# Row sums finished on TensorE, stages of the second hop and of the masked layer moved between blocks

### Which function is being tuned?

```python
# layer 0
outer = 0.01 * sum(h * (adj @ h), axis=1);  f = 1 - 0.1 * h - outer
# layer 1, two hops
for k in range(2): h = tanh(concat([adj @ h, h], 1) @ W[k])
# layer 2, masked: the last 100 non-zeros of a row count, halved one after another
mask = adj != 0; rank = cumsum(mask, 1); deg = rank[:, -1:]; k = minimum(deg, 100)
w = mask * where(rank - (deg - k) > 0, 0.5 ** (k - (rank - (deg - k))), 0);  f = w @ (h @ weight) + bias
# layer 3
hid = tanh(concat([h, t], 1) @ W1 + b1);  XB = h @ B.T
f = hid @ W2 + b2 + adj @ XB - sum(adj, axis=1, keepdims=True) * XB
```

### What does the change do?

1. L1B's last chunk: its last total moves from block 14 to block 12 (`LAST_TOTALS`), and it is no longer folded by DVE. After block 15 PE sums it over partitions itself (`row_sums`): the 16 small products that were stage "row sums", and four more whose weights are the 128 x 128 pieces of the total and whose moving operand is a column of ones. The sums go to the other accumulator bank; the first `weigh` of L2 waits for `rowsum_ready` because of that.
2. Masks 0 to 3 of L2 are made in L1B's last chunk (`MASKS_AHEAD`). SP issues L2's first load ahead of the fourth counts DMA, which now waits for PE's sums.
3. Stage tables: in L1B "turn" from 12 to 13, the stages ahead of it a block earlier but stage 5 a block later; the first chunk of L2 has a join at block 1, the turn at 7, two weights on DVE.
4. L2's joins: all after block 4, as 64-row pieces in pairs that run side by side (16 records, as L1267), in place of 128-row ones.
5. `keep_rows` moves from SP to ACT, right after ACT wrote `rowsT`; one small copy of the left over rows moves to ACT.
6. L1A's first chunks: the stages of left over rows two or three blocks earlier, "added" and "tanh" one.
7. The end: the last chunk's evacuation, join, add and store are done in two halves, through two PSUM banks.

```diff
-for _name, _n in (("hop0", P), ("w1t", 2), ("b1", 2), ("t", 1), ("ident", P), ("join", D), ("full", 1),
+for _name, _n in (("hop0", P), ("w1t", 2), ("b1", 2), ("t", 1), ("ident", P), ("join", D), ("full", 1), ("one", 1),
...
-SUMMED = 4 * NC + 1
+SUMMED = 4 * NC - 1
...
-    return (3, 13) if c else ()
+    return (3, 13) if c else (8, 13)
...
+MASKS_AHEAD = {12: 0, 13: 1, 14: 2, 15: 3}
+LAST_TOTALS = {14: 12}
+LAST_FOLDED = 5
+SUMS_AT = 15
...
-STAGES_L1A = {1: 2, "added": 4, "tanh": 6, "hop": 8, "hopped": 10}
-STAGES_L2 = {0: 2, "join0": 4, "join1": 5, 4: 5, 5: 7, 6: 10, 7: 13, 8: 15}
-STAGES_L1B = {1: 3, "added": 5, "tanh": 6, 3: 7, 4: 8, 5: 10, "turn": 12, "turned": 13, 6: 14, 8: 15}
+STAGES_L1A = {1: 2, "added": 3, "tanh": 5, "hop": 8, "hopped": 10}
+STAGES_L2 = {0: 2, "join": 4, 4: 5, 5: 7, 6: 10, 7: 13, 8: 15}
+STAGES_L1B = {1: 2, "added": 4, "tanh": 5, 3: 6, 4: 7, 5: 11, "turn": 13, "turned": 14, 6: 15, 8: 15}
...
-         L2: {"tanh": 0, 4: 0, 5: 2, "turn": 8, "turned": 9, 6: 10, 7: 10, 8: 11,
-              "row sums": 14},
+         L2: {"tanh": 0, "join": 1, 5: 1, "turn": 7, "turned": 7, 6: 9, 8: 9, "left rows": 13},
...
-LEFT_L1A = {"counts": 2, "weights": 3, "left": 5, "left out": 7}
+LEFT_L1A = {"counts": 0, "weights": 1, "left": 2, "left out": 4}
...
-    return [(k, before) for k in SUM_STAGES]
+    return [("last " + k, before) for k in SUM_STAGES]
...
-        sums_p = accA[:, (NC - 1) % 2, CH:CH + NT]
+        sums_p = accA[:, NC % 2, 0:NT]
...
+        def last_nat(h):
+            return (nat, tr)[h][:, 0:2 * D]
+        def last_half(t, h):
+            return t[:, h * 2 * D:(h + 1) * 2 * D]
...
+        def left_rows_of(eng, c):
+            eng.wait_ge(copy_used, copied_no(L1B, c, 1) + 1)
+            eng.dma_start(loS[4 * c:4 * c + 4, :], chunk(X[1], c)[LAST:P, :].bitcast(F16)).then_inc(left_rows, 16)
...
-                    sp.wait_ge(folded, SUMMED - 1)
+                    sp.wait_ge(sums_done, 1)
...
-            def left_rows_of(c):
-                sp.wait_ge(copy_used, copied_no(L1B, c, 1) + 1)
-                sp.dma_start(loS[4 * c:4 * c + 4, :], chunk(X[1], c)[LAST:P, :].bitcast(F16)).then_inc(left_rows, 16)
-            def keep_rows(c):
-                sp.wait_ge(tr_evac, tr_no(L2, c) + 1)
-                sp.dma_start(hT_d[ch(L2, c)], rowsT[:, :]).then_inc(hT_out, 16)
...
-                if issued["keep"] < NC - 2 and g >= PAIRS * (issued["keep"] + 2) + 2:
-                    keep_rows(issued["keep"])
-                    issued["keep"] += 1
...
-                if issued["left rows"] < NC and g >= LEFT_ROWS_AT[issued["left rows"]]:
-                    left_rows_of(issued["left rows"])
-                    issued["left rows"] += 1
-            LEFT_ROWS_AT = {NC - 3: 1, NC - 2: 3, NC - 1: 7}
-            issued = {"keep": 0, "left": 2, "left rows": NC - 3}
+                if g == 1:
+                    left_rows_of(sp, NC - 2)
+            issued = {"left": 2}
...
-                    counts_for(3)
+                    left_rows_of(sp, NC - 3)
...
-                    keep_rows(NC - 2)
...
+                    if (p, c, j) == (L2, 1, 0):
+                        counts_for(3)
...
-                        left_rows_of(c - 3)
+                        left_rows_of(sp, c - 3)
...
+                    if p == L2 and c < NC - 1:
+                        act.wait_ge(tr_evac, tr_no(p, c) + 1)
+                        act.dma_start(hT_d[ch(p, c)], rowsT[:, :]).then_inc(hT_out, 16)
...
+                if at == "last sums":
+                    act.wait_ge(intra_done, c + 1)
+                    act.wait_ge(swept, sweep_no(p, c) + 1)
+                    act.wait_ge(nat_done, nat_no(p, c))
+                    for h in range(2):
+                        nc.scalar.activation(accS[:, h * CH:(h + 1) * CH], accA[:, c % 2, h * CH:(h + 1) * CH], ACT.Copy)\
+                            .then_inc(acc_evac, 1)
+                if at == "last store":
+                    for h in range(2):
+                        act.wait_ge(nat_evac, nat_no(p, c) + 1 + h)
+                        act.dma_start(last_half(chunk(out, ch(p, c)), h), last_half(zS, h)).then_inc(rows_out, 16)
+                if at == "left rows":
+                    left_rows_of(act, c)
...
-                act.wait_ge(rows_out, 16 * 2 * NC)
+                act.wait_ge(rows_out, 16 * (2 * NC + 1))
...
-                    if at == "row sums":
-                        dve.wait_ge(sums_done, 1)
-                        nc.vector.tensor_scalar(rowsum[:, :], sums_p, -1.0, None, ALU.mult).then_inc(rowsum_ready, 1)
...
+                    if at == "last result":
+                        dve.wait_ge(side_ready, c + 1)
+                        rows_written()
+                        for h in range(2):
+                            dve.wait_ge(nat_done, nat_no(p, c) + 1 + h)
+                            nc.vector.tensor_tensor(last_half(zS, h), last_half(side, h), last_nat(h), ALU.add)\
+                                .then_inc(nat_evac, 1)
...
-                if b in totals_at(p, c):
-                    wait_landed(dve, p, c, b, first=True)
-                    of, total = block_of(p, c, b), totals(ch(p, c))
-                    if b == totals_at(p, c)[0]:
-                        if p == L1A and c == 0:
-                            dve.wait_ge(counted, NQ * NC)
-                        nc.vector.tensor_tensor(total, of[:, 0:W], of[:, W:BLK], ALU.add).then_inc(totalled, 1)
-                    else:
-                        for i in range(TQ):
-                            dve.wait_ge(totalled, totalled_no(p, c, b) - TQ + i)
-                            nc.vector.tensor_tensor(total, total, of[:, i * W:(i + 1) * W], ALU.add)\
-                                .then_inc(totalled, 1)
-                    if b == totals_at(p, c)[-1] and (p, c) != (L1B, NC - 1):
+                if (p, c) == (L1B, NC - 1):
+                    for k in totals_at(p, c):
+                        if LAST_TOTALS.get(k, k) == b:
+                            add_totals(p, c, k)
+                    if b == LAST_FOLDED:
+                        done = 2 * (NC - 1) * 8
+                        nc.vector.tensor_tensor(part_sums[:, 0:done], part_sums[:, 0:done], more_sums[:, 0:done], ALU.add)\
+                            .then_inc(folded, 1)
+                elif b in totals_at(p, c):
+                    add_totals(p, c, b)
+                    if b == totals_at(p, c)[-1]:
...
+                if (p, c) == (L1B, NC - 1) and b in MASKS_AHEAD:
+                    mask(L2, 0, MASKS_AHEAD[b])
...
+            def add_totals(p, c, b):
+                wait_landed(dve, p, c, b, first=True)
+                of, total = block_of(p, c, b), totals(ch(p, c))
+                if b == totals_at(p, c)[0]:
+                    if p == L1A and c == 0:
+                        dve.wait_ge(counted, NQ * NC)
+                    nc.vector.tensor_tensor(total, of[:, 0:W], of[:, W:BLK], ALU.add).then_inc(totalled, 1)
+                else:
+                    for i in range(TQ):
+                        dve.wait_ge(totalled, totalled_no(p, c, b) - TQ + i)
+                        nc.vector.tensor_tensor(total, total, of[:, i * W:(i + 1) * W], ALU.add)\
+                            .then_inc(totalled, 1)
...
-                    dve.wait_ge(folded, SUMMED - 1)
+                    dve.wait_ge(sums_done, 1)
...
-                    for b in range(2):
-                        mask(p, c, b)
-                    fold_totals(L1B, NC - 1)
-                    nc.vector.tensor_tensor(part_sums, part_sums, more_sums, ALU.add).then_inc(folded, 1)
...
-                    for b in range(2, 4):
-                        mask(p, c, b)
+                    dve.wait_ge(sums_done, 1)
+                    nc.vector.tensor_scalar(rowsum[:, :], sums_p, -1.0, None, ALU.mult).then_inc(rowsum_ready, 1)
+                    mask(p, c, 4)
...
-                    for b in range(4, LEAD):
-                        mask(p, c, b)
-                for k, e in early_stages(p, c, before, before2):
-                    epilogue(k, e)
+                    mask(p, c, 5)
+                    epilogue(4, before)
...
-                if p == L2 and at in ("join0", "join1") or p == L2 and c == NC - 1 and at == 1:
-                    parts = {"join0": (0, 1), "join1": (2, 3)}.get(at, (0, 1, 2, 3))
-                    if at != "join1":
-                        nat_free(nat_no(p, c, 0))
-                        pe.wait_ge(acc_evac, NC * p + c + 1)
-                    for j in parts:
-                        last = nc.tensor.matmul(nat_of(p, c)[:, j * D:(j + 1) * D], accS[:, j * P:(j + 1) * P], wt("join"),
+                if p == L2 and at == (1 if c == NC - 1 else "join"):
+                    nat_free(nat_no(p, c, 0))
+                    pe.wait_ge(acc_evac, NC * p + c + 1)
+                    for j, at, half in pieces(4):
```

(47 more changed lines are left out.)

### What did one profiled run look like?

One profiled execution on the slowest core, in us unless ns is written; L12 is line 12 of the kernel. 1 busy time (PEld: TensorE's weight loads), 2 busy tenths in 40 slices (PEclk: granted clock), 3 DMA queues, 4 the chain that ended last, 5 costly groups with the idle time before them and its releaser, 6 DMA issues.

```text
span 698.9 us, 10418 instructions
## 1 busy us (share of the span) xinstructions
PE 668.3 (96%) x3811; PEld 270.2 (39%) x3824; DVE 469.6 (67%) x813; ACT 192.5 (28%) x296; POOL 114.2 (16%) x132
## 2 busy tenths in 40 slices
PE   3999999999999999999999998899999999999997
PEld 1434433334433333333344443444444443333332
DVE  7777767777899999996888888899989810000000
ACT  1101111011111001101111116899998811111111
POOL 4110011110200000001222223222332211211111
PEclk9999999999999999999999999999999999999999
DMA  8999999998589999959999983999999479999992
GB/s 347 422 410 411 413 412 409 418 414 335 190 329 388 420 422 419 415 206 402 384 406 420 419 368 134 362 378 408 414 414 412 191 263 341 417 415 418 417 419 98
DMA packets 42098, 256.51 MB, mean 367 GB/s; under 512 B 5120, under 2 KB 11264, under 8 KB 11840
## 3 DMA queue, kind: packets, MB, share of 16 engines
q1 hardware_dynamic: 38712, 252.85, 89.6%
q10 hardware_dynamic: 3336, 3.00, 1.5%
HBM read 252.28 MB, written 3.54 MB: 366 GB/s over the span
## 4 chain that ended last, share of the span: by engine, by line
PE 53%; DMA 20%; DVE 19%; POOL 4%; issue 3%; ACT 0%; SPq 0%; DVEq 0%; ACTq 0%; POOLq 0%
PE accA L1373 37%; DMA cache<-adj_blocks 10%; DVE uS L1111 8%; DMA land<-adj_blocks 6%; PE accA L1424 4%; PE work L1408 4%; DVE uS L1155 3%; POOL rstd L762 2%; DMA rows_transposed<-rowsT 2%; PE work L1391 1%; PE work L1336 1%; POOL tS L772 1%; PE accA L1342 1%; PE work L1267 1%; PE work L1304 1%
## 5 line engine op out<-in xcount | busy, mean ns | idle before, releaser
L1373 PE MATMUL accA<-land,X 128*64 128x512 f32 x1568 | 374.1, 598 | 13.6 <-DVE X L1197 11.3
L1373 PEld LDWEIGHTS accA<-land,X 128*64 128x64 f32 x1568 | 110.6, 137 | 193.7 <-issue 166.9
L1155 DVE TENSOR_SCALAR uS<-land 128x1024 bf16<-128x1024 f32 (+1 forms) x196 | 134.5, 730 | 30.1 <-DMA land<-adj_blocks 28.4
L1111 DVE TENSOR_TENSOR uS<-uS,land 128x512 f32<-128x512 f32 x178 | 125.2, 704 | 9.6
L1373 PE MATMUL accA<-cache,X 128*64 128x512 f32 x480 | 120.1, 598 | 2.6 <-DMA cache<-adj_blocks 2.6
L591 ACT ACTIVATE wS<-work 128x1024 uint16<-128x1024 f32 x114 | 109.2, 1037 | 8.8 <-PE work L1408 8.7
L769 POOL TENSOR_TENSOR hS<-tS 128x256 f32<-128x256 f32 x24 | 23.5, 978 | 400.5 <-DVE tS L979 400.5
L1097 DVE TENSOR_TENSOR zS<-uS,work 128x256 f32<-128x256 f32 x8 | 3.4, 421 | 123.1 <-PE work L1267 106.9
L1408 PE MATMUL work<-uS,triA 128*128 128x512 bf16 x248 | 74.4, 380 | 2.2 <-DVE uS L1155 1.8
L1424 PE MATMUL accA<-wS,X 128*128 128x512 bf16 x251 | 74.7, 379 | 0.3
L850 ACT ACTIVATE accS<-accA 128x512 f32<-128x512 f32 x32 | 19.1, 598 | 177.3 <-PE accA L1373 165.5
(11 more groups left out here) (109 smaller groups left out, 417.4 us busy)
## 6 DMA issues: line engine op xcount, KB each, us to landing
land<-adj_blocks SPq DMA_DIRECT2D x221, 1024.0 KB, 10.3
cache<-adj_blocks SPq DMA_DIRECT2D x15, 1024.0 KB, 16.7
xin<-x_rows ACTq DMA_DIRECT2D x8, 128.0 KB, 7.6
out_rows<-zS ACTq DMA_DIRECT2D x8, 128.0 KB, 6.9
uS<-counts ACTq DMA_DIRECT2D x60, 4.0 KB
x_rows<-zS SPq DMA_DIRECT2D x7, 128.0 KB, 11.4
rows_transposed<-rowsT SPq DMA_DIRECT2D x7, 128.0 KB, 8.6
wS<-rows_transposed SPq DMA_DIRECT2D x7, 128.0 KB, 8.5
```

What stands on the lines that cost most here:

```text
L1111: nc.vector.tensor_tensor(total, total, of[:, i * W:(i + 1) * W], ALU.add)\
L1155: nc.vector.tensor_scalar(masks(p, c, b)[0:rows, :], block_of(p, c, b)[0:rows, :], 0.0, None, ALU.not_equal)\
L1373: last = nc.tensor.matmul(accA[k * D:(k + 1) * D, c % 2, :], tile(X[p % 2], TQ * q + k), of[:, k * W:(k + 1) * W], start=(b == 0), stop=(b ...
```

### How fast was the old version?

| | us |
|---|---|
| device time, median of 3 runs | 698.91 (698.21 to 699.77) |
| the profiled execution | 700.7, of which the span 698.9 |
| PE, busy | 668.3 (96%) |
| DVE, busy | 469.6 (67%) |
| ACT, busy | 192.5 (28%) |
| POOL, busy | 114.2 (16%) |
| DMA, mean share of 16 engines over the span | 367 GB/s |

### What was expected?

The prediction took PE (busy 96%) as first bound, DMA close behind. Terms -5.1 to L2's end, -0.6 and -0.3 gave -6.0 us: 694.7 for the profiled execution, 692.9 as median, range 687.0 to 697.0.

### Did it help?

Faster: a run takes 0.71% less time than it did.

The changed kernel takes 694.95 us (median of 6 runs, 694.12 to 696.41); the kernel before, run beside it, 699.91 (698.21 to 700.38). The ratio is 0.9929 [0.9914, 0.9945], a gain of 5.0 us. The forecast was 692.9 with a range of 687.0 to 697.0: the sign and the range were right. The time is 2.0 us above the forecast: 1.0 of it is size (-5.0 in place of -6.0), and 1.0 is that the kernel before ran slower here than in the three runs on which the forecast stood. In the experiments a ratio is to the kernel before, run beside each, with its 95% interval; only executions at a granted clock of 0.99 or more count, so two of experiment 2's four, the profiled one among them, are left out (0.76 and 0.85). The profiled execution of after took 695.46 us with a span of 693.7, against 700.7 and 698.9 before: -5.2, where the sum of terms gave -6.0.

What follows compares the result with a forecast made beforehand.

Steps and rivals of the forecast that it cites:

- L1B's turns: Pass L1B: DVE's wait for POOL ahead of the clip is hidden, DVE's period falls under PE's: -3.1 us, bounds -3.6 and -2.0.
- the chunk of seven: L1B's chunk with seven loads, which need 17.5 us: a late load there was charged at 0.4 us.
- L1A: Pass L1A: the 0.9 us wait before L1304 goes, but PE then waits for a load: 0, bounds 0 and -0.9.
- From L1B to L2's first join: From L1B's last product to L2's first join: 22.9 us in place of 24.9, -2.0, bounds 0 and -3.3.
- L2, PE's side: PE's work in L2: 0.31 by the join and 0.32 at the turn saved each chunk, 5.2 us with smaller terms.
- L2, DMA's side: L2's loads stay 2.86 us apart, last landing at 550.7, L2 ends at 557.0: -5.1 in place of PE's 10.3.
- L2's tail: After L2's last landing: two masks, clip, turn, two triangles and three weights follow, 6.3 us to L2's end.
- L3 and the end: L2's last join in L3 falls from 1.04 to 0.47 us, -0.6; the end done in halves, -0.3.
- (1): Rival in L2: PE alone bounds the pass, faster masks bring faster loads: -11.2, 687.7 us, chance 0.19.
- (2): Rival in L1B and L2's start: the waits only move, DVE stays L1B's bound: about 697.0 us, chance 0.13.
- (3): Rival in L2: counts DMAs queue behind keep_rows' store on ACT, PE's triangles wait: +7, 706 us, chance 0.07.

Runs made afterwards that it cites:

- experiment 2: Kernel before with only L1B's table of stages changed as in the change: ratio 0.9941 [0.9921, 0.9960], 4.1 us, from two executions.
- Experiment 7: Changed kernel with the left over stages in L1A's second chunk at blocks 1, 2, 3, 5 in place of 0, 1, 2, 4: 694.89 us, ratio 0.9929.
- experiment 4: Changed kernel with PE's row sums put behind the weight product of the chunk before, not ahead of it: 694.41 us, ratio 0.9918.
- experiment 8: Changed kernel with no weights on DVE in L2's first chunk, in place of blocks 8 and 13: 699.58 us, ratio 0.9989.
- experiment 1: Changed kernel with each load of L2 bringing only the first half of its 1 MiB, so results partly wrong: 690.03 us, ratio 0.9854.
- experiment 5: Changed kernel with 64 bytes between rows of the counts table, so each 4 KB copy is four packets of 1 KB: 691.62 us, ratio 0.9883.
- experiment 10: Kernel before with the counts table padded alone, so each copy is four packets of 1 KB: 699.88 us, ratio 0.9999.
- experiment 11: Changed kernel with the store of the hop's rows (keep_rows) issued from SyncE again, as in the kernel before: 695.32 us, ratio 0.9939.
- experiment 12: Changed kernel with padded counts, row sums behind the weight product, and block 9's weights in place of block 8's on DVE: 690.9 us, ratio 0.9872.

### Why was the prediction right, and where not?

**L1B's turns: right mechanism, undersized.** -4.0 against -3.1, outside the bounds. POOL's square costs DVE 0.72 us and not 1.2, with which I had DVE just under PE's pace, so PE's own 15.07 us a chunk holds, as forecast. Six periods at 0.64 are 3.9 us, where I had five at 0.55 and one at 0.8: the first period lost 0.8 as well, not only the last; and the 0.4 that I charged for a late load in the chunk of seven did not come up: no wait for a load stands in L1B. Experiment 2 measures the term by itself: 4.1, with an interval of 2.8 to 5.5.

**L1A: no gain shown, as forecast, but by another way.** The -0.8 of the table holds 0.2 of L0, and the rest is no more than runs of the same code differ by. I had named the wait that goes and the load waits that should take its place. What came is a wait of 1.60 us for ScalarE, behind the two left over stages that the change had moved up; I had costed these stages for DVE's side only. That late start then spares the load waits of the later chunks. Experiment 7 shows both halves of the exchange, and there the forecast's rule holds: who arrives 1.8 us earlier waits for all of it at the landings.

**From L1B to L2's first join: failed.** -0.3 against -2.0. By the forecast's own clock, from the last sweep product at 421.50, the join comes after 25.1 us and was to come after 22.9. Up to the clip the sum holds: DVE's clip is at 431.65, 10.15 us in, forecast 10.1, and the sums took 1.36 us (421.50 to 422.86), forecast 1.3. Then it fails in two steps. "PE starts block 8 at 10.8": the turn, at 432.10, is ahead of that block, and it starts at 432.91, 11.4 in. And the 12.1 us from there took PE's work as free of waits (its items, 13 blocks at 0.866 and three stages at 0.43, add up to 12.6; behind the turn the trace has only two small stages, and 12.2 us without the wait), but 1.46 are lost at 437.44 (1.30 by the record) for the weights of block 8, which the diff's `(8, 13)` gives to DVE while its queue is full of masks. This step of the diff I had not costed at all. The join's start, 3.1 after the last product in place of 2.6, comes from the weight product behind the sums (experiment 4: 0.3). The 1.30 can't be had by giving the weights back, since POOL's cast then takes 6.77 us (experiment 8).

**L2, PE's side.** 0.36 us a chunk and not 0.63 (experiment 1). The turn's 0.3 came in every chunk. The join is the term that was mis-sized: with the gap ahead of it the new one takes 0.71 us of PE's time in L2, where I had 0.47 from a row of L3. The two old ones took 0.78, so 0.07 is saved and not 0.31.

**L2, DMA's side: the bound was right, and two errors cancelled.** The fifth load was to be issued 2.7 us earlier and is so by 4.5 (440.2 to 435.6), as what lies ahead gave more; it lands 6.1 us earlier (446.5 to 440.4), where 3.5 were forecast. The pace was to stay and slowed from 2.83 to 2.91 us a load behind the fifth, 2.8 us over 38 loads. So the last landing is at 550.9, forecast 550.7, and that it fits so well is luck. With the counts in four packets the pace is 2.80 in the changed kernel (experiment 5) and 2.81 in the kernel before (experiment 10): the packets of 4 KB cost the one 0.11 us a load and the other 0.02. That the packets are a cause of the slower pace is shown, by four traces with small ones and seven with large ones (experiment 10); that it is one or a few trailing engines is argued from the 0.13 at the end of L2 and from the landing signals: with packets of 4 KB the last comes 6.8 to 8.5 us behind the eighth at L2's last load (4.8 in the kernel before), with packets of 1 KB 3.4 to 4.0. The 0.11 and 0.02 can't be set against each other, since the start of experiment 10's L2 was disturbed: over the last 19 loads the packets cost both kernels about the same, 0.10 us a load before and 0.09 in the changed one. What differs is what comes of it: 3.4 us of L2 in the changed kernel and 1.5 in the kernel before. The stores and small copies have their part of the engines too: a load per 2.91 us is 360 GB/s, of the 416 that all move from 510 to 540. That the store's place leaves the pace as it is, which the sum took for granted, is shown by experiment 11 alone: 2.90 with SyncE, 2.91 with ScalarE.

**L2's tail.** From the last landing to the end 7.0 us, and not 6.3. The chain that ended last, after, shows that it doesn't go through the last load at all (start, us, what):

```profile
532.91 15.35 DMA land<-adj_blocks
...
548.89 1.10 DVE uS L1199
...
550.36 0.18 DVE var L1012
...
550.61 1.05 POOL rstd L773
...
551.73 0.96 POOL tS L783
...
552.71 0.81 DVE hS L1024
```

The second last load holds up DVE's mask, and DVE's reduction and variance stand behind that mask in its queue; POOL's root, clip and turn follow. The forecast's path went from the last load through two masks, clip and turn to the triangles and weights; the reduction, the variance and POOL's root and product, 550.00 to 552.69 here, were not in it. This is also what the 3.6 us at L2's turn are: with late loads the price is paid in the epilogue.

**L3 and the end** came as forecast, 0.47 for the join, -0.3 at the end.

**The rivals.** (1), PE alone bounds L2, is refuted by the landings and by experiment 1; and had it been so, 690.0 and not 687.7 would have come, since it took over my sizes. (2), turns still 15.6 apart: refuted, 15.07. (3), the counts behind the store: no wait for counts in after, the store lands in 6.7 us.

### What carries over to other kernels?

When a queue is as close behind the first bound as here, half the gain on the first bound goes to it (10.2 us against the kernel before with half the bytes, experiment 1, and 5.0 as it stands), and an edit of the queue is worth more after the change than before it (3.4 us of L2 against 1.5): try the two together. Look at how small copies are cut into packets, not only at the mean share of the DMA engines: here copies of 4 KB into one partition, 8 in a chunk against six loads of 1 MiB, held every load's landing back (2.91 us apart against 2.80 with the same copies in four packets). An unchanged time need not mean that an edit did nothing: compare it by stage (experiment 10). And before a stage's start time is compared between two runs, ask how far a pass that neither changes moves it (here L0, by 1.8 us). Where a step moves in one engine's order, follow each of its neighbours in that queue (here evacuation, weights, variance), since a wait in one list of an engine shows up as another engine's.

### What did the runs show of the hardware?

- A copy of 4 KB to one partition was one packet of 4096 bytes (0.16 us) whether it was written as 4 pieces or as 16, as long as these lay next to each other in DRAM; a gap of 64 bytes behind each KB made four of it, and issuing it then took ScalarE 0.56 us in place of 0.22. Landings went from 2.91 to 2.80 us apart, with the bytes and the GB/s the same to 1%. In experiment 11 the pace did not depend on who issues the store (2.90 us a load against 2.91). The time to landing did, 6.7 us from ScalarE against 9.8 from SyncE for the same 128 KB.
- POOL's cast took 0.74, 1.35, 2.06 and 6.77 us in four kernels (after, experiment 12, before, experiment 8). In each it ended 0.25 us after a run of DVE's masks, and it took 0.40 us where DVE stood idle (after, 424.01).
- Around 3.86 us of idle time the granted clock had a mean of 0.77 in one stretch of 10 us and 0.89 in the next (experiment 8): it was 0.50 from 445.5 to 452.3, from 1.1 us after the end of the idle time on, and 1.00 on both sides. The 2.03 us of idle time in experiment 10 were followed by products twice as far apart for 3.4 us, in which the clock was 0.50 (mean of the window 0.85). The 1.57 in the same place of the kernel before, and the 1.30 in after, left it at 1.00.
